# State-space layer: input statistics taken in other places, and the residual sum made by accumulating transfers on two output tiles

**Profile.** How to read it: one execution, slowest core, us unless ns; L and a number is a source line. 1 busy time by engine, 2 the same in 40 slices (tenths; PEclk the granted TensorE clock), 3 DMA queues, 4 the chain that set the end, 5 groups by cost and what they waited for, 6 DMA issues and landing times. The chain is left out here.

```text
span 4280.0 us, 53507 instructions
## 1 busy us (share of the span) xinstructions
PE 3884.5 (91%) x17085; PEld 2311.0 (54%) x17085; DVE 3078.0 (72%) x3127; ACT 2283.8 (53%) x3634; POOL 1372.1 (32%) x1106
## 2 busy tenths in 40 slices
PE   6999999999999999946999999465999999999999
PEld 5777768686868677622444444243444444444444
DVE  4767676666767675557887885355878878878878
ACT  2867667676858585834433432212644644644644
POOL 2857666675757485822111100222000000000000
PEclk8999999999999999967999999687999999999999
DMA  4323333342423232221111111776010010010010
GB/s 125 84 85 96 98 88 106 81 111 74 115 79 104 79 105 73 54 76 49 54 49 50 49 53 46 195 207 203 4 44 16 29 44 16 28 44 16 28 44 15
DMA packets 115528, 312.07 MB, mean 73 GB/s; under 512 B 47890, under 2 KB 49506, under 8 KB 105586
## 3 DMA queue, kind: packets, MB, share of 16 engines
q1 hardware_dynamic: 106802, 276.75, 21.2%
q0 software_dynamic: 7504, 24.80, 2.3%
q10 hardware_dynamic: 1008, 7.67, 0.5%
HBM read 203.12 MB, written 101.30 MB: 71 GB/s over the span
## 5 line engine op out<-in xcount | busy, mean ns | idle before, releaser
L417 POOL TENSOR_TENSOR probs_lo<-probs,probs_hi 128x512 fp32r<-128x512 f32 x848 | 1169.4, 1394 | 639.7 <-ACT probs L463 618.5
L530 DVE TENSOR_REDUCE maxima<-m_psum 128x1 fp32r<-128x1024 f32 x512 | 625.5, 1222 | 371.7 <-PE m_psum L706 370.8
L462 ACT ACTIVATE probs_hi<-s_psum 128x512 fp32r<-128x512 f32 x1024 | 613.4, 599 | 383.5 <-PE o_psum L735 221.9
L2431 PE MATMUL psum<-mixes,last_weights 128*128 128x512 f32 x1728 | 751.2, 593 | 0.0
L463 ACT ACTIVATE probs<-s_psum 128x512 f32<-128x512 f32 x1024 | 609.0, 595 | 0.0
L2431 PEld LDWEIGHTS psum<-mixes,last_weights 128*128 128x128 f32 x1728 | 328.2, 190 | 409.1 <-issue 409.1
L719 PE MATMUL s_psum<-q_all,k_hi 128*128 128x512 f32 x1024 | 430.9, 421 | 26.0 <-ACT probs L463 25.7
L735 PE MATMUL o_psum<-probs_lo,v 128*112 128x512 f32 x1024 | 412.5, 403 | 12.6 <-DVE probs_lo L610 6.5
L720 PE MATMUL s_psum<-q_all,k_lo 128*128 128x512 f32 x1024 | 405.0, 396 | 0.0
L730 PE MATMUL o_psum<-probs_hi,v 128*112 128x512 f32 x1024 | 404.6, 395 | 0.0
L2438 PE MATMUL psum<-xp,last_weights 128*128 128x512 f32 x864 | 383.2, 597 | 18.4 <-DVEq L2315 13.3
(11 more groups left out here) (329 smaller groups left out, 5941.0 us busy)
## 6 DMA issues: line engine op xcount, KB each, us to landing
xin<-x SPq DMA_DIRECT2D x17, 1536.0 KB, 6.7
xin<-in_x SPq DMA_DIRECT2D x16, 1536.0 KB, 7.4
k_hi<-k_rows_hi SPq DMA_DIRECT2D x128, 192.0 KB, 3.4
xres<-x SPq DMA_DIRECT2D x16, 1536.0 KB, 7.2
k_rows_hi<-stage_hi SPq DMA_DIRECT2D x48, 256.0 KB, 2.1
k_rows_lo<-stage_lo SPq DMA_DIRECT2D x48, 256.0 KB, 2.3
q_rows_hi<-stage_hi SPq DMA_DIRECT2D x48, 256.0 KB, 2.4
q_rows_lo<-stage_lo SPq DMA_DIRECT2D x48, 256.0 KB, 2.5
```

The source lines that it names most:

```text
L417: pool.tensor_tensor(probs_lo[:, u % RING, :], probs[:, u % RING, :], as_f32(probs_hi[:, u % RING, :]), ALU.subtract).then_inc(pool_low.ne ...
L462: nc.scalar.activation(probs_hi[:, u % RING, :], s_psum[:, u % 2, :], ACT.Exp, scale=SCALE)
L530: nc.vector.tensor_reduce(maxima[:, g % 2, tile:tile + 1], source, AX.X, ALU.max, negate=True).then_inc(rows_max.next(), 1)
L2431: ins = nc.tensor.matmul(bank, conv_w[:, t, down, factor, m * P:(m + 1) * P], mixes[:, factor, t, down:down + S, :].rearrange("p a b -> p ...
```

**Timings so far.**

| what | value |
|---|---|
| median of 3 runs | 4286.31 us |
| profiled execution, its own time | 4282.44 us |
| its span in the profile | 4280.0 us |
| granted TensorE clock, whole span | 0.961 |
| stretch 2298 to 2384 us (86 us): TensorE busy, granted clock | 81.37 us, 1.00 |
| the same stretch: VectorE, ScalarE, GpSimd busy | 72.91, 31.84, 11.68 us |
| stretch 2470 to 2556 us (86 us): TensorE, VectorE busy | 85.98, 72.51 us |
| `xres + y` (L1373) | 16 times 1751 ns |
| statistics of the input (L104), 1900 to 2650 us | 42 times 677 ns |

**Reference program.**

```python
def _L1(x, ...):                       # u: [8, 1024, 384]
    fx = layernorm(u, ln1_g, ln1_b)
    Bu = einsum('ph,blh->blp', B_bar, fx)            # complex, 192 states
    xs = associative_scan(lam_bar, Bu)               # over the 1024 places
    y = 2 * real(einsum('hp,blp->blh', Cc, xs)) + D * fx
    y = gelu(y) + fx
    fy = layernorm(y, ln2_g, ln2_b)
    z1, z2 = split(fy @ W_enc.T)
    y = (z1 * gelu(z2)) @ W_dec.T + fy
x = x + _L0(_gn(x)); x = x + _L1(_gn(x)); x = x + _L2(_gn(x)); x = x + _L3(_gn(x))
```

**Change tried.** The residual sum leaves VectorE: GpSimd issues, for each batch, three transfers from SBUF to SBUF that add `y` onto the residual tile, once all six pieces of fy are made. There are two residual tiles instead of one, and the input is loaded into one of them a batch ahead. The input statistics of batch i + 3 are taken one by one, three in the outputs of batch i and three in the activations of batch i + 1, and combined in the latter; in the passes before batch 0 they stay where they were.

```diff
@@ -883,7 +883,8 @@
-        xres = sb("xres1", [P, CT, T])
+        residuals = [sb(f"xres1_{n}", [P, CT, T]) for n in range(2)]
+        xres = residuals[0]
...
@@ -1130,23 +1131,31 @@
             def store(i):
                 sp.wait_ge(out_made.sem, out_made.at(2 * CT, i))
...
+                             residuals[i % 2][:, :, :].rearrange("p t n -> p (t n)")).then_inc(stored, 16)
+
+            def load_residual(i):
+                sp.dma_start(residuals[i % 2][:, :, :].rearrange("p t n -> p (t n)"),
+                             x_in[i:i + 1].rearrange("a (p t) n -> p (a t n)", t=CT)).then_inc(res_loaded, 16)
 
             for i in range(-3, B):
+                if i == -1:
+                    load_residual(0)
                 if i == 0:
-                    sp.dma_start(xres ..., x_in[0:1] ...).then_inc(res_loaded, 16)
+                    load_residual(1)
...
                 if i >= 1:
                     store(i - 1)
-                    sp.wait_ge(out_measured.sem, out_measured.at(1, i - 1))
-                    sp.wait_ge(stored, 16 * i)
-                    sp.dma_start(xres ..., x_in[i:i + 1] ...).then_inc(res_loaded, 16)
                 if batch(i + 1):
                     sp.wait_ge(scanned.sem, scanned.at(3, i + 1))
...
+                if i >= 1 and batch(i + 1):
+                    sp.wait_ge(out_measured.sem, out_measured.at(1, i - 1))
+                    sp.wait_ge(stored, 16 * i)
+                    load_residual(i + 1)
@@ -1169,6 +1178,11 @@  (GpSimd, behind its sums of batch i + 2)
+                if batch(i):
+                    pool.wait_ge(res_loaded, 16 * (i + 1))
+                    pool.wait_ge(f_made.sem, f_made.at(2 * CT, i))
+                    for t in range(CT):
+                        pool.dma_start(residuals[i % 2][:, t, :], y[:, t, :], accum_op=ALU.add).then_inc(res_added, 16)
@@ -1260,9 +1274,13 @@  (VectorE from here on)
+            def measure(i, n):
+                if n == 0:
+                    dve.wait_ge(x_loaded, 16 * (i + 1))
+                gn.vector_stats(xin[:, :], n, n + 1, step)
+
             def moments(i):
-                dve.wait_ge(x_loaded, 16 * (i + 1))
-                gn.vector_moments(dve, xin[:, :], step, None, gn_moments)
+                gn.vector_total(dve, 2 * CT, step, None, gn_moments)
@@ -1367,18 +1385,17 @@
-            def add_residual(i, half):
-                dve.wait_ge(res_loaded, 16 * (i + 1))
-                dve.wait_ge(f_made.sem, f_made.at(CT * (half + 1), i))
-                nc.vector.tensor_tensor(xres[:, :, cols(half)], xres[:, :, cols(half)], y[:, :, cols(half)], ALU.add).then_inc(res_added.next(), 1)
-
             def outputs(i, first, end):
+                xres = residuals[i % 2]
                 for n in range(first, end + 1):
                     if n < end:
                         m, half = n % CT, n // CT
-                        dve.wait_ge(res_added.sem, res_added.at(half + 1, i))
+                        if n == 0:
+                            dve.wait_ge(res_added, 16 * CT * (i + 1))
                         dve.wait_ge(decoded.sem, decoded.at(n + 1, i))
...
+                    if first == 0 and n < CT and batch(i + 3):
+                        measure(i + 3, n)
                     if n > first:
...
@@ -1405,6 +1422,11 @@
             def activations(i):
                 for n in range(2 * CT + 2):
+                    if i >= 1 and batch(i + 2):
+                        if n < CT:
+                            measure(i + 2, CT + n)
+                        if n == CT + 1:
+                            moments(i + 2)
                     if n < 2 * CT:
...
@@ -1441,7 +1463,9 @@
                 if batch(i - 1):
                     outputs(i - 1, EARLY, 2 * CT)
-                if batch(i + 3):
+                if batch(i + 3) and not here:
+                    for n in range(2 * CT):
+                        measure(i + 3, n)
                     moments(i + 3)
...
@@ -1464,9 +1488,7 @@
                 if here:
                     apply_gate(i, 3)
-                    add_residual(i, 0)
                     apply_gate(i, 4)
-                    add_residual(i, 1)
                     apply_gate(i, 5)
                     outputs(i, 0, early(i))
```

More of the change, by code:

```diff
@@ L899, in s5_layer @@
                         for n in range(2))
-        x_loaded, res_loaded, stored = (ctx.enter_context(nc.semaphore(n)) for n in ("x_loaded1", "res_loaded1", "stored1"))
+        x_loaded, res_loaded, res_added, stored = (ctx.enter_context(nc.semaphore(n)) for n in (
+            "x_loaded1", "res_loaded1", "res_added1", "stored1"))
         def flat(tile, first, count):
@@ L1093, in s5_layer @@
         hid_made = signal("hid_made", 2 * CT)
-        res_added = signal("res_added", 2)
         decoded = signal("decoded", 2 * CT)
@@ L1132, in store @@
                 sp.wait_ge(out_made.sem, out_made.at(2 * CT, i))
-                sp.dma_start(x_out[i:i + 1].rearrange("a (p t) n -> p (a t n)", t=CT), xres[:, :, :].rearrange("p t n -> p (t n)")).then_inc(stored, 16)
+                sp.dma_start(x_out[i:i + 1].rearrange("a (p t) n -> p (a t n)", t=CT),
+                             residuals[i % 2][:, :, :].rearrange("p t n -> p (t n)")).then_inc(stored, 16)
+            def load_residual(i):
+                sp.dma_start(residuals[i % 2][:, :, :].rearrange("p t n -> p (t n)"),
+                             x_in[i:i + 1].rearrange("a (p t) n -> p (a t n)", t=CT)).then_inc(res_loaded, 16)
             for i in range(-3, B):
+                if i == -1:
+                    load_residual(0)
                 if i == 0:
-                    sp.dma_start(xres[:, :, :].rearrange("p t n -> p (t n)"), x_in[0:1].rearrange("a (p t) n -> p (a t n)", t=CT)).then_inc(res_loaded, 16)
+                    load_residual(1)
                 if batch(i + 3) and i + 3 > 0:
@@ L1142, in _ @@
                     store(i - 1)
-                    sp.wait_ge(out_measured.sem, out_measured.at(1, i - 1))
-                    sp.wait_ge(stored, 16 * i)
-                    sp.dma_start(xres[:, :, :].rearrange("p t n -> p (t n)"), x_in[i:i + 1].rearrange("a (p t) n -> p (a t n)", t=CT)).then_inc(res_loaded, 16)
                 if batch(i + 1):
```

**After the run.** The kernel needs nearly the same time, 0.43% less.

| | before | after |
|---|---|---|
| median | 4286.47 us (7 runs) | 4267.99 us (7 runs, 4262.40 to 4275.24) |
| ratio, 95% interval | | 0.9957 [0.9946, 0.9969], which is 13.3 to 23.1 us less |
| profiled execution, its own time | 4282.44 us | 4268.22 us |
| its span, granted clock | 4280.0 us, 0.961 | 4266.4 us, 0.963 |
| stretch 2298 to 2384 us: TensorE, VectorE busy | 81.37, 72.91 us | 84.85, 73.54 us |

The kernel is 18.5 us faster by the medians. The waits of TensorE from 2100 to 2560 us in the changed kernel answer to the earlier trace rows; the columns are the total in us, the number of times and the longest.

What follows compares the result with a forecast made beforehand. The prediction took TensorE to bound the layer. Removing its 13.2 us of waits for `hid` gave 4286.3 - 13.2 = 4273 us, between 4265 and 4285, with a chance of 0.73 of being faster by over 0.2%.

Steps and rivals of the forecast that it cites:

- TensorE bounds the layer, and only its waits count: From 2298 to 2384 us TensorE is busy 81.37 of 86 us; a VectorE instruction is worth only what TensorE waits for it.
- TensorE's waits of 5.7 us for `prod`: Waits for the products of the turn, 2100 to 2560 us; they lie ahead of everything the change touches and should stay.
- fall into gaps in which VectorE waits for TensorE: Moved statistics, 0.68 us each, and combining, about 0.9 us, fit gaps such as the 1.22 us ahead of an activation.
- The gain is 13.2 us, the listed waits: TensorE's waits for `hid`, 2100 to 2560 us, vanish: 2.71 us in each of four batches and a few under 1 us.
- The two sums cover the small waits: Two sums of 1.75 us go from between the later gates, which covers TensorE's waits of under 1 us.
- The transfers are well in time: Accumulating transfers have some 36 us, minus the issue; estimated at two to three times a plain load's 7.2 us.
- The slowdown that was feared: Transfers take six times the plain load, 43 us; outputs start about 8 us late per batch, about 4313 us; slower 0.11.

**Why the prediction was right in its outcome, and wrong in two steps.**

The forecast was 4273 us, between 4265 and 4285, from a gain of 13.2 us; the kernel took 4268.0 us, 18.5 us less than before by the medians.

**The main cause.** The kernel is faster because 4.3 us of VectorE work, the six statistics of a later batch and their combining, no longer stand ahead of the first product of the gate (`hid`), for which TensorE waited 2.7 us in each of four batches; in three of them it then waited 0.8 us more for the fourth product. With the statistics moved alone the kernel took 4268.0 us against 4285.1 us before in the same series, and a batch took 85.9 us, as with the whole change (4268.0 us against 4286.5 in its own series, 85.9 us a batch). With the residual sum alone changed, made by transfers in place of two VectorE sums a batch, it took 4282.8 us, ratio 0.9994 with an interval of 0.9984 to 1.0003, and a batch took 90.4 us in the mean, against 90.1 before.

**TensorE bounds the layer, and only its waits count: right.** VectorE lost 28 us of sums, and this brought nothing that can be told from zero, since none of it lay ahead of a product that TensorE was short of. TensorE's waits of 5.7 us for `prod`, products that VectorE makes ahead of the scan, were said to stay and stayed, 5.8 us. The statistics were said to fall into gaps in which VectorE waits for TensorE; its idle time in the activations went from 58.3 to 45.2 us, and the spacing of the batches rose nowhere.

**The gain is 13.2 us, the listed waits: mis-sized.** The prediction took the gain from the profile's list of TensorE's waits for `hid`. The four spacings of the stores of five batches fell by 16.7 us in all, from about 90.1 to 85.9 us each. The list leaves out some 0.16 us of each gap, since the matmul ahead of it is drawn 0.59 us long where the next could have started 0.43 us after it; and it leaves out what the granted clock costs behind a gap: it was 0.66 for 5 us in one of the four batches, which made that batch 0.64 us longer than its neighbours. Measured from the encoder's first matmul to the decoder's, a batch was 4.03 us shorter, where the waits listed in it, 2.71 and 0.79 us, add up to 3.50.

**The two sums cover the small waits: wrong.** The prediction put the waits of about 0.8 us down to the two sums `xres + y` between the later products of the gate. In one batch of the kernel before TensorE resumed at 2419.29 us, on the fourth product of the gate, which VectorE began at 2418.56; the first of the two sums began at 2419.15, behind that product. It could not delay it. Both waits of a batch came from the statistics: with the statistics moved alone and the sums in place no wait for the gate's product was left, and without the sums, but with the statistics in place, 11.6 of 13.2 us stayed on the list and the spacing did not fall. That the total did not suffer from this error is luck: both parts were changed at once, and the statistics alone took away the waits that the prediction shared out between the two.

**The transfers are well in time: right, with less room than was said.** The three transfers of a batch, which add `y` onto the residual tile, were given some 36 us, and two to three times the 7.2 us of a plain load. In the changed kernel GpSimd issued them at 2377.24 us, and the first output started at 2408.99, 31.8 us later; each landed 10.1 us after its issue in the median and 13.7 at most, and the three issues take 2.6 us together. So they were done with some 15 us to spare. The slowdown that was feared, transfers that take six times the plain load and a time of 4313 us, did not come. The Trainium skill, "DMA: Bandwidth & Descriptors", section "Issuing engines are not separate DMA queues", says that transfers of all issuing engines run on the same 16 DMA engines and interleave. The traces agree: the store of 1536 KB, which is issued just behind the transfers, landed in 8.6 us in place of 5.0, and in 5.0 again when the transfers were left out. Only SyncE waits for that store, before it loads the next residual, and TensorE's waits were the same with the transfers and without them, 5.8 us.

**The measured 18.5 us.** The trace gives 16.9 us from the first to the last store of the layer. The difference to the medians, 1.6 us, lies inside the interval of 13.3 to 23.1 us and needs no cause. The spans of the two profiled executions differ by 13.6 us only, since in the changed kernel's the part before the first store took 0.9 us more and the part behind the last one 2.4 us more.

**What to carry to other kernels.**

Look for what stands in an engine's order ahead of the first instruction for which the bounding engine waits, and move that. Work that stands behind it, and ahead of no other such instruction, brought nothing here when it was taken away, although VectorE was busy 72.91 of 86 us. A change that takes two pieces of work away is to be tried piece by piece: here the cheaper edit, with one tile and no transfers, has the whole gain within the scatter. Size a wait by the spacing of a repeated event, a store or the first matmul of a stage, and not by the list of waits alone.

**What the runs showed of the hardware.**

- Behind a wait of 2.7 us in a stream of matmuls that is otherwise dense, the granted clock can fall: it was 0.66 over the following 5 us (part at 1.2, the rest at 2.4 GHz) in one of four batches of the kernel before and in three of four of the kernel with the residual sum alone changed, and 1.00 in the others, although the wait was the same to 0.02 us. Behind the waits of 1.15 us it stayed at 1.00 in the changed kernel. The Trainium skill, "TensorE: Matmul & The Clock Gate", section "Part 1: The HAM clock gate", says that an idle array is clocked at 1.2 GHz and a busy one at 2.4, and that the point of change shifts from run to run against the work; the rows agree in that the same wait was followed by either clock, here within one execution.
- Three accumulating transfers of 512 KB from SBUF to SBUF, issued together, landed in 10.1 us in the median, with a store of 1536 KB beside them; a plain load of the same 1536 KB took 6.5 us in that layer. GpSimd took 0.85 to 1.53 us for the issue of one.
